# Second cross-attention: probabilities turned in 32 x 32 blocks, means in row tiles of 32 keys

### What does this kernel compute?

```python
def _L1_xattn_ref(x, latents, mask, Wq, Wkv, Wout, bout, g_media, b_media, g_latent, b_latent):
    ...
    xn = layer_norm(x, g_media, b_media)            # x: (64, 257, 128)
    ln = layer_norm(latents, g_latent, b_latent)    # latents: (64, 32, 128)
    q = (ln @ Wq).reshape(B, Q, NUM_HEADS, DIM_HEAD).transpose(0, 2, 1, 3) * scale
    kv_input = jnp.concatenate([xn, ln], axis=1)
    k, v = jnp.split(kv_input @ Wkv, 2, axis=-1)
    ...
    sim = jnp.einsum('bhqd,bhfd->bhqf', q, k)
    sim = jnp.where(full_mask[:, None, None, :], max_neg, sim)
    alphas = jax.nn.softmax(sim, axis=-1)
    out = jnp.einsum('bhqf,bhfv->bhqv', alphas, v)
    return out.transpose(0, 2, 1, 3).reshape(B, Q, HIDDEN) @ Wout + bout
```

### What does the change do?

Second cross-attention: the context rows, normalised with gain and bias, are stored to memory during the experts and come back per batch as ten blocks of 32 keys, once for each quarter of the partitions (four transfers). The mask becomes a row of numbers that is broadcast by DMA, four buffers deep, and VectorE adds it while it takes the maximum. GpSimd multiplies by the reciprocal sum. VectorE turns the probabilities in 32 x 32 blocks, SBUF to SBUF. The means are 40 matmuls per batch with 32 rows each, in four row groups and four PSUM banks, and ScalarE copies them out. Queries and projection are spread over the batches. Experts: the gain and bias move to VectorE (two operations per tile), the down matmuls come ahead of the turn, and expert weights are requested earlier.

```diff
+                def store_pair(i, s):
+                    sp.wait_ge(normed, i * UNITS + (s + 2))
+                    for b in range(2):
+                        for k in range(2):
+                            rows = cx.rows_dram[bass.ds(i * (2 * UNITS) + (2 * s + b), 1), 16 * k:16 * k + 16, 0:8, :].rearrange("b k r d -> (b k) r d")
+                            sp.dma_start(rows, ct[:, s % RING, 2 * b + k, :]).then_inc(cx.rows_stored[s % RING], 16)
+
+                def next_pair(i, s):
+
+                    store_pair(i, s - 3)
+                    sp.wait_ge(turned, i * UNITS + (s - RING + 2))
+                    nc.sync.nop(nofuse=True)
+                    sp.wait_ge(cx.rows_stored[s % RING], (i * 2 + s // RING) * 64)
+                    load_pair(i, s)
...
+                sp.dma_start(cx.low_dram, cx.low[:]).then_inc(cx.mask_stored, 16)
...
+                    next_pair(0, s)
+                    if s == 6:
+                        sp.wait_ge(down_made, NCH)
+                        load(1, 0)
...
+                        next_pair(i, s)
+                        if s % NCH == 2 and not (last and s > NCH):
+                            sp.wait_ge(down_made, i * UNITS + NCH * (s // NCH))
+                            nc.sync.nop(nofuse=True)
+                            load(i, s // NCH + 1)
...
                         up(i, s, first)
+                        if not (first and s == 0):
+                            down(i, s - 1, first and s < 3)
                         if not (first and s < 1):
                             turn(i, s - 2, first)
-                        if not (first and s == 0):
-                            down(i, s - 1, first and s < 3)
...
-                        keys = cx.keyT[:, bass.ds(i * (2 * UNITS) + 2 * s, 2), 0:256]
-                        src = TC[s % 2].rearrange("p (b k) -> p b k", b=2)
-                    nc.scalar.activation(keys, src, ACT.Identity, scale=cx.affine[:, 0:1], bias=cx.affine[:, 1:2]).then_inc(kept, 1)
+                        keys = cx.keyT[:, bass.ds(i * (2 * UNITS) + 2 * s, 2), 0:256].rearrange("p b (r k) -> p b k r", r=8)
+                        src = TC[s % 2].rearrange("p (b k r) -> p b k r", b=2, r=8)
+                    nc.scalar.activation(keys, src, ACT.Copy).then_inc(kept, 1)
...
-                        ins = nc.vector.tensor_scalar(ct[0:rows, at, m, :], ct[0:rows, at, m, :], moments[0:rows, at, m, 0:1],
-                                                      rstd[0:rows, at, m:m + 1], ALU.subtract, ALU.mult)
+                        ins = nc.vector.scalar_tensor_tensor(ct[0:rows, at, m, :], ct[0:rows, at, m, :], moments[0:rows, at, m, 0:1],
+                                                             cx.media[0:rows, 0, :], ALU.subtract, ALU.mult)
+                    ins.then_inc(centred, 1)
+                    dve.wait_ge(centred, i * UNITS + (s + 2))
+                    for m in range(tiles):
+                        ins = nc.vector.scalar_tensor_tensor(ct[0:rows, at, m, :], ct[0:rows, at, m, :], rstd[0:rows, at, m:m + 1],
+                                                             cx.media[0:rows, 1, :], ALU.mult, ALU.add)
                     ins.then_inc(normed, 1)
...
+                        normalise(i, s - 1, first, False)
                         measure(i, s)
-                        normalise(i, s - 1, first)
+                        dve.wait_ge(measured, i * UNITS + (s + 2))
+                        nc.vector.nop(nofuse=True)
                         gather(i, s)
                         j, c = divmod(s, NCH)
                         dve.wait_ge(down_made, i * UNITS + (s + 1))
...
+        low = sb("d_low", [128, 4, KEYS])
+        xr = sb("d_xr", [128, 2, BLOCKS, 128])
...
+        P, pT = sb("d_p", [128, 2, GROUPS, BLOCKS * 32]), sb("d_pT", [128, 2, GROUPS, BLOCKS * 32])
+        nmax, total, rtotal = (sb(f"d_{n}", [128, 2, GROUPS]) for n in ("nmax", "total", "rtotal"))
+        a = sb("d_a", [128, 2, HEADS, 4, LAT])
...
+        O = [core.bank[:, 2 + j, 0:128] for j in range(4)]
+        Q, OUT = core.bank[:, 6, :], core.bank[:, 7, 0:128]
...
+                def mask(i, b, first=False):
+                    n = i * EIGHT + b
                     if not first:
-                        sp.wait_ge(s_made, (n - 1) * 4)
-                        sp.wait_ge(xv_made, n - 1)
-                    sp.dma_start(key[:, b % 2, 0:KEYS], keyT[:, bass.ds(n, 1), :].rearrange("p a k -> p (a k)")).then_inc(key_loaded[b % 2], 16)
-                    sp.dma_start(maskb[0:1, b % 2, :], cx.mask_dram[bass.ds(n, 1), :]).then_inc(key_loaded[b % 2], 16)
+                        sp.wait_ge(max_made, (n - 3) * GROUPS)
+                    sp.dma_start(low[:, b % 4, :], cx.low_dram[bass.ds(n, 1), :].broadcast_to([128, KEYS])).then_inc(low_loaded[b % 4], 16)
+
+                def rows(i, b, first=False):
+
+                    n = i * EIGHT + b
+                    if not first:
+                        sp.wait_ge(o_made, n - 1)
+                    for j in range(4):
+                        sp.dma_start(xr[32 * j:32 * j + 32, b % 2].rearrange("p r d -> p (r d)"),
+                                     cx.rows_dram[bass.ds(n, 1)].rearrange("b k r d -> (b k) (r d)")).then_inc(xr_loaded[b % 2], 16)
...
+                for b in range(4):
+                    mask(0, b, True)
+                for c in range(NCH):
+                    sp.wait_ge(lat_kept, c + 1)
+                    sp.dma_start(cx.rows_dram.rearrange("b k r d -> (b k) r d")[c * CHUNK:(c + 1) * CHUNK, BLOCKS - 2, :].rearrange("(m p) d -> p m d", p=128),
+                                 lat_rows[:, 4 * c:4 * c + 4, :]).then_inc(lat_stored, 16)
...
+                def normalise(i, u):
+                    b, g = divmod(u, GROUPS)
+                    pool.wait_ge(recip, i * UNITS + (u + 1))
+                    p = P[:, b % 2, g, 0:KEYS]
+                    nc.gpsimd.tensor_tensor(p, p, rtotal[:, b % 2, g:g + 1].broadcast_to([128, KEYS]), ALU.mult).then_inc(normed, 1)
+
+                nc.gpsimd.tensor_copy(keyT[:, :, CTX - 1:EDGE], latT[:].rearrange("p (b q) -> p b q", b=BATCH)).then_inc(latents_placed, 1)
...
+                def queries(i, b):
+
+                    r, ahead = b % 4, b // 4 + 1
+                    if not (isinstance(i, int) and (i * 2 + ahead) * 4 + r == 0):
+                        pe.wait_ge(q_copied, (i * 2 + ahead) * 4 + r)
                     for h in range(4):
-                        ins = nc.tensor.matmul(Q[r % 2][:, 128 * h:128 * h + 128], wqk[:, 4 * r + h, :], latT[:, bass.ds((i * 2 + g) * 128, 128)],
+                        ins = nc.tensor.matmul(Q[:, 128 * h:128 * h + 128], wqk[:, 4 * r + h, :], latT[:, bass.ds((i * 2 + ahead) * 128, 128)],
                                                start=True, stop=True)
                     ins.then_inc(q_made, 1)
...
+                def scores(i, b, g, first):
+                    u = b * GROUPS + g
+                    if g == 0 and b % 4 == 0:
...
-                        pe.wait_ge(xv_copied, i * 8 + (b + 1))
+                        pe.wait_ge(max_made, i * UNITS + (u - 1))
+                    nc.tensor.matmul(S[u % 2], q[:, b // 4, b % 4, 4 * g:4 * g + 4, :].rearrange("p h q -> p (h q)"),
+                                     keyT[:, bass.ds(i * EIGHT + b, 1), :].rearrange("p a k -> p (a k)"), start=True, stop=True).then_inc(s_made, 1)
+
+                def means(i, b, first=False):
+
+                    n = i * EIGHT + b
+                    pe.wait_ge(xr_loaded[b % 2], (i * (EIGHT // 2) + b // 2) * 64 + 64)
+                    pe.wait_ge(turned, (n + 1) * GROUPS)
+                    if not first:
+                        pe.wait_ge(o_copied, n)
+                    for k in range(BLOCKS):
+                        for j in range(4):
+                            rows = slice(32 * j, 32 * j + 32)
+                            ins = nc.tensor.matmul(O[j], xr[rows, b % 2, k, :], pT[rows, b % 2, :, 32 * k:32 * k + 32], start=(k == 0), stop=(k == BLOCKS - 1))
+                    ins.then_inc(o_made, 1)
...
+                def project(i, b):
+
+
+                    ago, r = divmod(b - 5, 4)
+                    if r == 0:
+                        pe.wait_ge(o_copied, (i * 2 + ago + 1) * 4)
+                        if not (isinstance(i, int) and i * 2 + ago == 0):
+                            pe.wait_ge(out_added, i * 2 + ago)
+                    for h in range(4 * r, 4 * r + 4):
+                        ins = nc.tensor.matmul(OUT, wvo[:, h, :], a[:, ago % 2, h].rearrange("p b q -> p (b q)"), start=(h == 0), stop=(h == HEADS - 1))
+                    if r == 3:
+                        ins.then_inc(out_made, 1)
...
+                def body(i, first, last):
+                    for b in range(EIGHT):
+                        scores(i, b, 0, first)
+                        scores(i, b, 1, first)
+                        if not (last and b >= 4):
+                            queries(i, b)
```

(224 more changed lines are left out.)

139 lines of the change are left out of this document (48 added, 91 removed).

### What does the profiler show before the change?

The page is one execution under the profiler, slowest core; times in us unless marked ns, Lnnn a source line. Parts: engine busy times, 40 slices in busy tenths (PEclk is TensorE's granted clock), DMA queues, the critical chain, the costliest instruction groups (busy, mean ns, idle before and its releaser), DMA issues. The chain is left out here.

```text
span 1557.0 us, 36288 instructions
## 1 busy us (share of the span) xinstructions
PE 1352.4 (87%) x12406; PEld 1029.3 (66%) x12406; DVE 877.7 (56%) x2792; ACT 780.5 (50%) x1774; POOL 146.5 (9%) x432
## 2 busy tenths in 40 slices
PE   5799999667759999996899999999999999577755
PEld 2677777266546777774688888888888886212333
DVE  3577777578443444444555555555555554654387
ACT  2577777368315444443555554455555554443423
POOL 0122221264001111110000000000000000000000
PEclk8899999889669999998999999999999999787955
DMA  3333332000013121110000000000000000000000
GB/s 91 90 74 74 73 73 59 1 1 0 0 29 103 55 62 47 48 42 1 20 16 21 17 19 15 15 19 19 15 15 19 15 21 4 1 0 1 20 1 27
DMA packets 58224, 47.57 MB, mean 31 GB/s; under 512 B 11048, under 2 KB 55600, under 8 KB 58032
## 3 DMA queue, kind: packets, MB, share of 16 engines
q1 hardware_dynamic: 58160, 46.74, 11.1%
HBM read 36.07 MB, written 1.18 MB: 24 GB/s over the span
## 5 line engine op out<-in xcount | busy, mean ns | idle before, releaser
L1423 ACT ACTIVATE d_p<-bank,d_nmax 128x289 f32<-128x289 f32 x256 | 129.0, 504 | 238.7 <-DVE d_nmax L1469 238.7
L1361 PE MATMUL bank<-d_pT,d_xv 128*128 128x128 f32 x1536 | 220.3, 280 | 0.1
L1469 DVE TENSOR_REDUCE d_nmax<-bank 128x1 f32<-128x289 f32 x256 | 116.9, 457 | 171.1 <-PE bank L1342 169.4
L1361 PEld LDWEIGHTS bank<-d_pT,d_xv 128*128 128x128 f32 x1536 | 191.3, 191 | 12.2 <-ACT d_pT L1415 6.4
L1341 PE MATMUL bank<-d_key,d_q 128*128 128x289 f32 x512 | 167.3, 408 | 0.6 <-ACT d_q L1408 0.4
L1159 ACT ACTIVATE c_hs<-bank,c_w 128x512 f32<-128x512 f32 x128 | 88.0, 687 | 144.6 <-PE bank L1082 143.1
L423 ACT ACTIVATE a_p<-a_p,a_nmax 128x257 f32<-128x257 f32 x256 | 109.4, 499 | 77.1 <-DVE a_nmax L456 77.1
L1350 PE MATMUL bank<-ident,d_p 128*128 128x128 f32 x768 | 125.9, 273 | 0.1
L1415 ACT ACTIVATE d_pT<-bank 128x384 f32<-128x384 f32 x256 | 123.2, 481 | 0.9 <-PE bank L1350 0.8
L1082 PE MATMUL bank<-yT,c_w 128*128 128x512 f32 x256 | 116.9, 601 | 4.8 <-DMA c_w<-in_L_ffn_w 4.8
L1091 PE MATMUL bank<-c_w,c_hs 128*128 128x128 f32 x1024 | 119.7, 275 | 0.0
(11 more groups left out here) (268 smaller groups left out, 2294.6 us busy)
## 6 DMA issues: line engine op xcount, KB each, us to landing
d_key<-x_keyT SPq DMA_DIRECT2D x64, 144.5 KB
a_ctT<-in_ctxT SPq DMA_DIRECT2D x64, 128.5 KB, 2.1
a_low<-mask_low SPq DMA_DIRECT2D x64, 128.5 KB, 3.0
c_ct<-in_ctx SPq DMA_DIRECT2D x64, 128.0 KB, 2.2
c_w<-in_L_ffn_w SPq DMA_DIRECT2D x8, 514.0 KB, 3.9
xT<-in_xT SPq DMA_DIRECT2D x4, 256.0 KB, 3.6
a_vlast<-values_last SPq DMA_DIRECT2D x4, 256.0 KB, 6.4
d_maskb<-mask_bf SPq DMA_DIRECT2D x64, 0.5 KB
```

Of the source, the lines that this page charges most:

```text
L1361: ins = nc.tensor.matmul(OP[:, 128 * g:128 * g + 128], xv[:, b % 2, k, :], pT[:, u % 2, k, :], start=(k == 0), stop=(k == 2))
L1423: nc.scalar.activation(P[:, u % 4, 0:KEYS], S[u % 2], ACT.Exp, bias=nmax[:, u % 4:u % 4 + 1], accum_out=total[:, u % 4:u % 4 + 1]).then_in ...
L1469: nc.vector.tensor_reduce(nmax[:, u % 4:u % 4 + 1], S[u % 2], AXX, ALU.max, negate=True).then_inc(max_made, 1)
```

### How long did it take before?

| what | value |
|---|---|
| time, median of 3 runs (lowest to highest) | 1558.21 us (1554.83 to 1563.8) |
| profiled execution: time, span, mean granted clock | 1558.95 us, 1557.0 us, 0.923 |
| busy shares of the span: PE, PEld, DVE, ACT, POOL | 87%, 66%, 56%, 50%, 9% |
| busy in 1000 to 1200 us (second cross-attention), of 200 us: PE, DVE, ACT, POOL | 200.0, 109.0, 102.3, 0 us |
| busy in 560 to 620 us (experts), of 60 us: PE, DVE, ACT, POOL | 60.0, 26.5, 27.8, 9.7 us |
| DVE multiply of 128x289 by the reciprocal sum (L1449), mean | 372 ns |
| DVE masked minimum of 128x257 in the first cross-attention (L456), mean | 422 ns |
| ACT exponential of 128x289 (L1423) and the read of its sum, means | 504 and 193 ns |
| ACT copy of 128x512 queries (L1408), mean | 598 ns |
| DMA moved in 1000 to 1200 us, and in 460 to 480 us | 17 GB/s, and 214 GB/s |

### What did the forecast say?

TensorE was taken to bound the second cross-attention: 4.77 us a batch removed, 2.5 added, 147 us saved in all; with new waits, 5 us for the stage's start and 5 back in the experts, about 1,420 us, range 1,388 to 1,480.

### Faster or slower?

The edit saved 6.7% of the run time.

The changed kernel takes 1456.22 us (median of 4 runs, 1452.82 to 1458.97) against 1558.15 us before; the ratio is 0.9333 with a 95% interval of 0.9305 to 0.9361. It is faster by about 102 us, and it ends 36 us above the forecast of 1,420 us.

The account below looks back on a forecast made before the run.

Parts of the forecast that it names:

- TensorE bounds the stage: Second cross-attention: TensorE busy in all 200 us, other engines about half; removing 4.77 and adding 2.5 us saves 2.3 a batch.
- The means themselves: Second cross-attention: four sets of full means (2.68 us a batch) become 40 row-tiled matmuls running side by side, 2.5 us.
- the way to the slower side that the forecast named: The 40 row-tiled matmuls do not overlap, take 8.8 us a batch; kernel ends near 1,810 us; slower given 0.06.
- GpSimd's product: Second cross-attention: estimated 0.7 us for 289 columns, 2.8 us a batch, from 0.40 us for 128 columns.
- VectorE's block turn: Second cross-attention: estimated at 0.4 us, like its 372 ns multiply; with minimum and reciprocal about 4.2 us a batch.
- DMA: Second cross-attention: about 800 KB per batch arrive, 130 GB/s, below the 214 seen.
- The sum: Whole forecast: 6.25 us a batch, plus new waits and longer stage start, less 5 us in experts; about 1,420 us.
- new waits: Second cross-attention: an allowance of 0.1 to 0.2 us a batch on top of 6.25 us.
- the gain that the sum took back from the experts: Experts: 5 us taken back, with TensorE staying the bound there.
- The later start of the stage: Start of the second cross-attention: allowed 5 us for a longer start.

### Why was the prediction right, and what it missed?

- **The main cause of the gain: TensorE's time in the second cross-attention.** The forecast said that TensorE bounds the stage and that what is taken off it comes out at the end. It was busy in all of the 200 us between 1000 and 1200 before. A batch took 8.55 us and takes 6.37 us after the change, away from the places where TensorE's loop jumps back. With 15 transposes per batch put back on TensorE, 98 us of its time by their spacing, the program took 93 us longer, 1549.51 us.
- **Where in TensorE.** Masks (0.44 us a batch), transposes of probabilities (1.32) and of key rows (0.33) left the engine: 2.09 us, nearly the whole difference of 2.18. The means themselves gained little, 2.68 to 2.44 us, and the scores became 0.14 dearer (four took 1.92 us and take 2.06). Row tiles were not the gain but its condition: with 32 x 32 block turns on VectorE the means have to work on 32 keys at a time, and only side by side are these no dearer than full matmuls. The forecast put them at 2.5 us, from four row-tiled matmuls in the first cross-attention that took 0.72 us together. With the same matmuls ordered one row group after another they took 10.0 us and the program 2080.94 us: this was the way to the slower side that the forecast named, and it was the loop order that decided it. The swapped order changes the PSUM bank of neighbours along with the row group, and no run separates the two. The Trainium skill ("TensorE: Matmul & The Clock Gate", Part 3: Packing small matmuls) says that small tiles of the array can run several matmuls at once, and that a weight load overlaps matmuls in flight only when its row group is another one. The two orders, 2.44 and 10.0 us, agree.
- **The other engines fitted below, as forecast.** GpSimd's product took 665 ns (forecast 0.7 us). VectorE's block turn took 502 ns where 0.4 was taken from a multiply; 0.4 us a batch more, which stayed off the path. DMA moved 118 GB/s in the stage, under the 214 GB/s seen elsewhere, and no gap of TensorE in the stage ended on a transfer. The margin is not large: in the last four batches, which have no queries, TensorE waited 0.28 to 0.64 us each for VectorE's maximum.
- **The step that failed: a missing term, the jump back of TensorE's loop.** The sum allowed 0.1 to 0.2 us a batch for new waits and made the stage 64 equal batches. With the 40 small matmuls a batch has 104 matmul records on TensorE where it had 67. That raised the code of one turn of its loop, eight batches, from about 70 KB to about 106 KB (by the instruction queue), and from then on it was fetched anew in every turn: five gaps of 3.7 to 4.2 us, 20.0 us together, and after each of them some microseconds at half clock, which cost 12.0 us. With TensorE's loop written out, and nothing else changed, the stage went from 434.4 to 402.4 us and the kernel from 1456.22 to 1419.17 us. So the term is 32 us in the stage, 6.4 us a jump: 4.0 of standing still and 2.4 lost at the lower clock. That the length matters was shown the other way round too: the kernel before, which has no such gap, got gaps of 2.80 and 2.19 us when two turns were put into one body. But length alone does not make the gap: with the small matmuls ordered one row group after another, the same loop was fetched anew as well, and its five jumps back left at most 0.29 us. What TensorE still has to work off at the jump seems to cover the fetch; that was not tested.
- **What was luck.** The time lies in the range of 1,388 to 1,480 us because the range was wide, not because this term was seen. And that the kernel with the loop written out comes so close to 1,420 is partly chance: its stage took 402.4 us where the sum had about 410, since the allowance for new waits was not needed, and outside the stage the gain that the sum took back from the experts did not come.
- **Beside the Trainium skill.** The Trainium skill ("Runtime: NRT & Kernel Launch", Instruction fetch mechanics) states that code is fetched ahead in blocks of 16 KiB and that a taken branch to code outside the current window of two pages stalls for a fetch. The trace agrees on the blocks, 89 packets for 1.46 MB or 16.4 KB each, and on the stall of 3.7 to 4.2 us; but the body of about 70 KB is longer than two such blocks, and its jumps showed no gap and no new fetch. The same section of the Trainium skill gives 128 KiB for TensorE's store; here a body of about 70 KB was kept and one of about 106 KB was not. On both the measurement decides.
- **Small terms.** The later start of the stage was forecast at 5 us and was 4.8. The 5 us to be got back in the experts did not come: their down matmuls ran from 475.0 to 711.0 us before and from 474.7 to 710.8 after, at a TensorE that is busy without a gap in both, though VectorE's busy time rose from 26.5 to 35.8 us in the 60 us from 560 on. After the last maximum 3.2 us were added, which the sum did not have. The next layer's first matmul starts 11.3 us after it instead of 9.6, since two sets of means and a projection are still to do; that is 1.7 us. The rest lies in layers that were not changed, and with the loop written out it was not there (253.0 us after the last maximum in place of 256.1).

### What carries over to other kernels?

When a stage is bound by TensorE, price each step by the spacing of starts on that engine and look for those that need no matmul: masks and turns moved to engines with half their time free were worth nearly all of this gain. Order row-tiled matmuls so that neighbours in the queue lie in different row groups (and, as here, in different PSUM banks). And count the code: before a loop body on one engine grows, look at what the instruction queue moves per turn. Where it is fetched in every turn and the engine stands still at the first instruction of the body, write the loop out, since straight code was fetched without loss here, or keep the body short.

### What did the runs show of the hardware that was not expected?

- A jump back to a body of about 106 KB held TensorE up for 3.7 to 4.2 us, to one of about 140 KB in the kernel before for 2.2 to 2.8 us, and to one of about 70 KB for nothing that is seen. With the small matmuls ordered one row group after another, a body of the same 106 KB cost 0 to 0.29 us, though it was fetched anew in each turn. In the two kernels with the shorter gaps TensorE takes longer for each record (a batch of 67 records in 8.55 us, and 80 records of means in 10.0 us, against 104 in 6.37 us), so that more time of work may stand in its queue at the jump. This was not tested, and the other DMA traffic differs too: about 18 and 49 GB/s, against 118 GB/s in the changed kernel.
- TensorE's granted clock fell to 0.50 while its records fill every window: with one row group at a time it was busy in 2.00 of 2.00 us and went from 24 records in 2 us at clock 1.00 to 11 at 0.50. From 1020 to 1200 us the mean granted clock of that run was 0.70, with TensorE busy in 179.82 of 180 us.
- Matmuls of 32 rows that follow one another in one row group and one PSUM bank took 0.167 us each at full clock, less than the 0.22 us of a full 128 x 128 x 128 matmul (0.67 us for three); side by side they took 0.061 us each.
